# Transposes and values ahead of the value projection in a retention and expert layer

## The chip, the cores and the metric

The kernel runs on one core of one Trainium2 chip. The metric is the device time in microseconds (us), the median of several runs.

## The reference

Input is x, 8 sequences of 1024 tokens with 128 channels, all in float32. The first half of the layer is a retention block (attention without softmax, with a decay mask), the second half a mixture of 8 experts of which each token uses 2. Cut to what is computed:

```
q, k, v, g = x @ wq, x @ wk * 16**-0.5, x @ wv, x @ wg     # 8 heads, key 16, value 32
qr, kr     = rotary(q), rotary(k)
qk         = (qr @ kr.T) * decay_mask                        # causal
qk         = qk / max(|sum of a row of qk|, 1)
out        = qk @ v;  out = out * rsqrt(mean(out**2) + eps)
h1         = layernorm(x + (silu(g) * out) @ wo)
logits     = h1 @ router.T;  the best 2 of 8 experts, softmax weights over the two
y          = sum over the two of w * (silu(h1 @ gate.T) * (h1 @ up.T)) @ down.T
result     = layernorm(h1 + y)
```

## The kernel before

**Stages.** `setup` loads and splits the weights. `attention` computes the retention block, h1, the logits and the routing, and scatters the rows of h1 to a scratch tensor in device memory, sorted by pair of experts. `experts` takes these rows in tiles of 128 through the two experts of their pair and scatters the result to the output. The change is in `attention` alone.

**Tiling.** The retention block goes by chunks of 128 tokens; two chunks are a pair, and there are 32 pairs (NPAIR), four to a sequence. Two pairs are a group of 512 tokens, 16 groups (GROUPS). Within a chunk the masked product of q and k is computed directly; what earlier chunks contribute comes through a state of 128 x 66 that is multiplied by the decay from chunk to chunk.

**Order.** Each engine has its own instruction list, written by hand as a loop over steps n from -3 to 36 (`steps`, L441). In step n TensorE works for several pairs at once: it projects q, k, v and the gate of pair n+2, computes the scores (q times k) of pair n+1 and the values (scores times v) of pair n. An even step also has the output projection (L625) and the logits (L646) of older groups, an odd step the transposes of h1 (L636) and of the roots (L605). The engines wait for each other only through counting semaphores, and each takes its own list strictly in order, so a wait holds all that stands behind it.

The parts that the change and the prediction speak of:

- `project_qk` (L503) and `rotate` (L864): TensorE writes q and k of pair n+2 to the PSUM bank ps_qk; VectorE multiplies them with cosine and sine in two instructions (L869, L870); GpSimd adds the two to qk_tok (L807), once TensorE's `update` of this step is done.
- `transpose_qk` (L572): four transposes of qk_tok back into ps_qk. ScalarE's `upper_qk` (L715) makes four copies of them in SBUF: q for the even and the odd heads, k, and q.
- `project_v` (L514), `read_v` (L703), `project_gate` (L524), `read_gate` (L710): v and the gate of pair n+2 go through one PSUM bank, ps_vg, one behind the other. So the gate waits until ScalarE has copied v, and v waits until VectorE has read what `update` put into the same bank (semaphore kv_read).
- `update` (L533): products of k and v for the state, sums of k, and the sums of squares of the values of the pair before, all into ps_vg; VectorE's `read_update` (L902) takes them out and makes the new state.
- `scores` (L560), and on VectorE four times `causal` (L920), the mask.
- `values` (L579): 32 matmuls of the masked scores with v (L587), and up to 32 of the state with q (L599), into ps_o. ScalarE squares them (`square`, L728); VectorE multiplies them with the gate (`gate_values`, L931).
- `project_logits` (L646): 8 columns per matmul, into the bank ps_t beside the output projection, so it waits until VectorE has added that projection to x (resid, L961). ScalarE's `read_logits` (L758).
- `spread` (ScalarE, L741), `spread_root` (TensorE, L605) and `scale_values` (VectorE, L937): in odd steps the inverse roots of a group are spread over the head columns, transposed in two parts and multiplied in. The second part waits until VectorE has used the first.
- On VectorE an even step also has the inverse root in 13 small links (L146 to L155) woven between the masks, and LayerNorm (L160 to L173). GpSimd follows with LayerNorm's own inverse root (L819).
- The router works in batches of 16 chunks in the steps that `batch_at` (L446) names. For the first three batches: the first choice at the end of VectorE's steps 12, 20, 28; the second one step later; in steps 14, 22 and 30 TensorE's `prefix` (L253, L254, L257) behind the values, ScalarE's exponential behind the gate's copy (L244) and VectorE's weights. GpSimd scatters four chunks in each of the four steps after that (L292).

The lines that stand in TensorE's step behind the scores, which are those the change reorders:

```
if ahead:
    project_v(n + 2)
if not odd:
    project_logits(n)
if ahead:
    transpose_qk(n + 2)
if main:
    values(n)
```

Of the kernel before, what the change touches and what calls it, by code (L numbers as in the profile page):

```python
# [112 lines left out]
def wait(eng, sem, value):  # L113

    if isinstance(value, int) and value <= 0:
        return
    eng.wait_ge(sem, value)
# [255 lines left out]
def attention(nc, st, sb, ps, sem, args, T):  # L373
# [102 lines left out]
    with nc.Block() as block:  # L476
# [20 lines left out]
        def _(pe):  # L497
            def three_pass(out, w_hi, w_lo, x_hi, x_lo, first=True, last=True):
                pe.matmul(out, w_hi, x_hi, start=first, stop=False)  # L499
                pe.matmul(out, w_hi, x_lo, start=False, stop=False)  # L500
                return pe.matmul(out, w_lo, x_hi, start=False, stop=last)  # L501
# [12 lines left out]
            def project_v(n):  # L514
                i = n % 2
                wait(pe, gate_read, n)
                wait(pe, kv_read, n - 1)
                for c in range(2):
                    x = slice(c * P, (c + 1) * P)
                    mm = three_pass(ps_vg[:, c * V:(c + 1) * V], xT_hi[i][:, x], xT_lo[i][:, x],  # L520
                                    T["wall_hi"][:, 2 * D:2 * D + V], T["wall_lo"][:, 2 * D:2 * D + V])
                mm.then_inc(v_proj, 1)
# [49 lines left out]
            def transpose_qk(n):  # L572
                pe.wait_ge(qktok_done, n + 1)
                for k in range(4):
                    mm = pe.transpose(ps_qk[:, k * P:(k + 1) * P],
                                      qk_tok[n % 2][:, k % 2, (k // 2) * D:(k // 2 + 1) * D], ident)
                mm.then_inc(qkT_done, 1)
# [79 lines left out]
            def body(n):  # L657
                main, front, ahead = within(n, NPAIR), within(n + 1, NPAIR), within(n + 2, NPAIR)
                odd = n % 2 == 1
                if ahead:  # L660
                    project_qk(n + 2)
                if not odd:
                    project_out(n)
                if 0 <= n <= NPAIR:
                    update(n)
                if front:
                    scores(n + 1)
                if main and odd:
                    transpose_h1(n)
                if ahead:  # L670
                    project_v(n + 2)
                if not odd:
                    project_logits(n)
                if ahead:
                    transpose_qk(n + 2)
                if main:
                    values(n)
                batch = batch_at(n, 2)
                if batch:
                    pe.wait_ge(lg_read, tail(n)[2] + 1)  # L680
                    batch.prefix(pe, ps_t, ident)
                if odd:
                    spread_root(n, 0)
                if ahead:
                    project_gate(n + 2)
                if odd:
                    spread_root(n, 1)
                if not main and odd:
                    transpose_h1(n)
# [4 lines left out]
        @block.scalar  # L694
        def _(act):
            def upper_x(n):
                j = n % 2
                act.wait_ge(xT_loaded[j], 16 * (n // 2 + 1))
                wait(act, gate_proj, n - 1)
                wait(act, xlo_done, n - 1)  # L700
                act.activation(xT_hi[j][:], xT[j][:], ACT.Copy).then_inc(xhi_done, 1)

            def read_v(n):  # L703
                act.wait_ge(v_proj, n + 1)
                wait(act, o_done, n - 3)
                wait(act, kv_done, n - 3)
                act.activation(v32[n % PAIRS][:, :, :, 0:2 * HD],  # L707
                               ps_vg[:].rearrange("p (c g x) -> p c g x", c=2, g=4), ACT.Copy).then_inc(v_read, 1)

            def read_gate(n):  # L710
                act.wait_ge(gate_proj, n + 1)
                wait(act, og_done, n - 3)
                act.activation(gateT[n % PAIRS][:], ps_vg[:], ACT.Silu).then_inc(gate_read, 1)

            def upper_qk(n):  # L715

                act.wait_ge(qkT_done, n + 1)
                wait(act, o_done, n - 3)
                wait(act, kv_read, n - 3)
                q = ps_qk[:, 0:2 * P].rearrange("p (c i) -> p c i", c=2)  # L720
                k = ps_qk[:, 2 * P:].rearrange("p (c i) -> p c i", c=2)
                for par in range(2):
                    act.activation(q_par[n % PAIRS][:, :, par, :], q, ACT.Copy, scale=par_mask[par]).then_inc(qk_read, 1)
                wait(act, scores_done, 4 * (n - 1))
                act.activation(k32[n % 2][:], k, ACT.Copy).then_inc(qk_read, 1)
                act.activation(q32[n % PAIRS][:], q, ACT.Copy).then_inc(qk_read, 1)

            def square(n):  # L728
                act.wait_ge(o_done, n + 1)
                wait(act, kv_done, n)  # L730
                act.activation(o_sq[n % 2][:], ps_o[:], ACT.Square).then_inc(osq_done, 1)  # L731

            def shift_and_scale(n):
                g = tail(n)[1]
                if within(g, GROUPS):
                    act.wait_ge(ln_r_done, 2 * (g + 1))
                    for c in range(4):
                        act.activation(T["h1"][:, 4 * g + c, 0:D], resid[:, c, :], ACT.Identity, scale=ln_r[:, c:c + 1],
                                       bias=ln_shift[:, c:c + 1]).then_inc(h1_done, 1)

            def spread(n, part):  # L741
                g = tail(n)[0]
                if within(g, GROUPS):
                    act.wait_ge(rms_chain, RMS_LINKS * (g + 1))
                    wait(act, rT_done, 2 * g + part - 1)
                    r = rms_r[:, part * 2 * H:(part + 1) * 2 * H].rearrange("p (h o) -> p h o", o=1)
                    act.activation(rms_wide[part][:].rearrange("p (h d) -> p h d", d=HD),
                                   r.broadcast_to([P, 2 * H, HD]), ACT.Copy, scale=float(HD) ** 0.5
                                   ).then_inc(spread_done, 1)

            def upper_h1(n):
                g = tail(n)[1]
                if within(g, GROUPS):
                    act.wait_ge(h1T_done, g + 1)
                    wait(act, lg_done, g)
                    act.activation(h1T[:], ps_t[:], ACT.Copy).then_inc(h1T_read, 1)

            def read_logits(n):  # L758
                g = tail(n)[2]
                if within(g, GROUPS):  # L760
                    act.wait_ge(lg_done, g + 1)
                    act.activation(T["logits"][:, g * 4 * E:(g + 1) * 4 * E], ps_t[:, LOGITS_AT:LOGITS_AT + 4 * E],
                                   ACT.Copy).then_inc(lg_read, 1)

            def body(n):
                main, ahead = within(n, NPAIR), within(n + 2, NPAIR)
                odd = n % 2 == 1
                if main and odd:
                    shift_and_scale(n)
                if within(n + 3, NPAIR):  # L770
                    upper_x(n + 3)
                if main and odd:
                    upper_h1(n)
                if odd:
                    spread(n, 0)
                if ahead:
                    read_v(n + 2)
                if not odd:
                    read_logits(n)
                else:  # L780
                    spread(n, 1)
                if ahead:
                    upper_qk(n + 2)
                if main:
                    square(n)
                if ahead:
                    read_gate(n + 2)
                if not main and odd:
                    shift_and_scale(n)
                    upper_h1(n)  # L790
                batch = batch_at(n, 2)
                if batch:
                    batch.exponential(act)
                if 0 <= n < 4:
                    act.wait_ge(T["wide_loaded"], 16)
                    part = slice(n * GT, (n + 1) * GT)
                    act.activation(T["wide_hi"][:, part], T["wide"][:, part], ACT.Copy).then_inc(wide_read, 1)
            steps(body)
            routers[-1].exponential(act)

# [545 lines left out]
```

## Time and profile before

| | |
|---|---|
| median of 3 runs | 708.92 us (708.77 to 712.05) |
| the profiled execution | 710.88 us |
| its span, first to last instruction | 709.1 us |
| mean granted TensorE clock | 0.876 |
| busy: TensorE (PE) | 545.2 us, 77% |
| busy: VectorE (DVE) | 447.8 us, 63% |
| busy: ScalarE (ACT) | 282.7 us, 40% |
| busy: GpSimd (POOL) | 272.0 us, 38% |
| data moved by the DMA queues | 29.29 MB, mean 41 GB/s |

The profile is of one execution. An engine is busy while an instruction of its own runs; register, branch and semaphore instructions don't count. The ends of matmuls are modelled, and matmuls overlap: the time from the start of one group to the start of the next says more than a group's own duration. The granted clock is what the throttle let TensorE have: 1.00 is 2.4 GHz, 0.50 is 1.2 GHz. The pairs run from about 20 to 462 us, the last groups and the routing until about 505, the experts after that.

### The profile page before, as it was taken

The numbers are of one execution on the slowest core, as the hardware profiler recorded it, in microseconds if no ns is written. First come the engines' busy times: TensorE is split into PE (matmuls) and PEld (weight loads), VectorE is DVE, ScalarE is ACT, GpSimd is POOL, SyncE is SP. The second block draws the span as 40 slices with busy tenths as digits, with TensorE's granted clock in tenths as the row PEclk, the third lists the DMA queues.
The fourth block names the chain that finished last, engine by engine and source line by source line (L and its number), as shares of the span: only waits on it lengthen the run. The fifth ranks groups of instructions, "written<-read, shape, count | busy, mean of one in ns | idle before, by whom it ended". The sixth has DMA issues, their size and how long they took to land. (4 is left out here: it accounts for less than half of the span.)

```text
span 709.1 us, 17032 instructions
## 1 busy us (share of the span) xinstructions
PE 545.2 (77%) x6014; PEld 474.3 (67%) x6014; DVE 447.8 (63%) x1494; ACT 282.7 (40%) x658; POOL 272.0 (38%) x320
## 2 busy tenths in 40 slices
PE   2889789889878898888888986952039999999930
PEld 1777678678666786776676875752039989888830
DVE  2576865765786657767577667575217777777830
ACT  3533424334324343352532522321025676676640
POOL 2231311211212355111343410247401777777774
PEclk9999989889898898989899889885559999999975
DMA  4210100100001111100011000101443222222000
GB/s 155 80 32 10 31 24 9 31 24 9 24 11 32 36 39 40 31 10 24 25 39 46 17 17 1 33 23 46 112 95 82 66 78 69 75 68 61 31 18 0
DMA packets 36801, 29.29 MB, mean 41 GB/s; under 512 B 5948, under 2 KB 34119, under 8 KB 36464
## 3 DMA queue, kind: packets, MB, share of 16 engines
q1 hardware_dynamic: 29616, 18.73, 9.5%
q0 software_dynamic: 4992, 8.54, 3.7%
q10 hardware_dynamic: 2112, 0.95, 0.7%
q8 instruction: 50, 0.82, 0.5%
q14 instruction: 31, 0.25, 0.1%
HBM read 17.70 MB, written 12.31 MB: 42 GB/s over the span
## 5 line engine op out<-in xcount | busy, mean ns | idle before, releaser
L807 POOL TENSOR_TENSOR qk_tok<-rot_a,rot_b 128x512 f32<-128x512 f32 x32 | 40.5, 1267 | 213.0 <-PE ps_vg L556 152.1
L1196 POOL DMA_INDIRECT out_y<-yo,hx x92 | 90.9, 988 | 33.1 <-issue 32.8
L926 DVE TENSOR_TENSOR s<-ps_s,consts 128x512 f32<-128x512 f32 x128 | 83.0, 680 | 0.7 <-PE ps_s L567 0.7
L292 POOL DMA_INDIRECT scratch<-h,row x64 | 63.1, 985 | 33.2 <-issue 18.6
L707 ACT ACTIVATE v<-ps_vg 128x512 f32<-128x512 f32 x32 | 19.2, 600 | 141.8 <-PE ps_vg L501 141.8
L1242 DVE SCALAR_TENSOR_TENSOR a_sb<-g_sb,hx,ps_gu 128x128 f32<-128x128 f32 x184 | 55.2, 341 | 29.1 <-ACT g_sb L1167 29.1
L1091 PE MATMUL ps_gu<-wide_hi,hT_hi 128*128 x184 | 60.1, 327 | 1.6 <-DVE hT_lo L1232 1.6
L1112 PE MATMUL ps_y<-down,aT 128*128 x368 | 50.4, 280 | 10.9 <-ACT aT L1172 10.4
L819 POOL TENSOR_TENSOR ln_r<-ln_v,minus_half 128x4 f32<-128x4 f32 x16 | 16.5, 1033 | 103.3 <-DVE ln_v L173 103.2
L1112 PEld LDWEIGHTS ps_y<-down,aT 128*128 128x128 f32 x368 | 44.7, 191 | 15.2 <-issue 14.9
L1167 ACT ACTIVATE g_sb<-ps_gu 128x256 f32<-128x256 f32 x92 | 34.8, 378 | 46.5 <-PE ps_gu L1093 46.1
L1093 PE MATMUL ps_gu<-wide_hi,hT_lo 128*128 x184 | 52.0, 283 | 0.0
L1092 PE MATMUL ps_gu<-wide_lo,hT_hi 128*128 x184 | 51.9, 282 | 0.0
L935 DVE TENSOR_TENSOR og<-ps_o,gateT 128x512 f32<-128x512 f32 x32 | 22.0, 687 | 43.5 <-ACT o_sq L731 43.5
L499 PE MATMUL ps_vg<-wall_hi,xT_hi 128*128 128x256 f32 x64 | 21.7, 339 | 33.7 <-DVE qk_sum L879 33.7
L587 PE MATMUL ps_o<-s,v 128*32 128x128 f32 x1024 | 47.4, 344 | 0.0
L653 PE MATMUL ps_t<-rw,h1T 128*128 128x8 f32 x128 | 26.3, 334 | 27.4 <-DVE resid L961 26.7
L653 PEld LDWEIGHTS ps_t<-rw,h1T 128*128 128x128 f32 x128 | 25.2, 293 | 30.6 <-issue 29.5
L1159 ACT ACTIVATE yo<-z,ln_s,ln_r 128x128 f32<-128x128 f32 x92 | 37.9, 483 | 13.8 <-POOL ln_s L1188 13.7
L499 PEld LDWEIGHTS ps_vg<-wall_hi,xT_hi 128*128 128x128 f32 x64 | 13.0, 203 | 43.2 <-issue 43.2
L943 DVE TENSOR_TENSOR gated<-og,ps_t 128x512 f32<-128x512 f32 x30 | 20.6, 687 | 33.6 <-PE ps_t L621 33.6
L587 PEld LDWEIGHTS ps_o<-s,v 128*32 128x32 f32 x1024 | 34.8, 137 | 8.2 <-issue 6.2
(166 smaller groups left out, 1547.0 us busy)
## 6 DMA issues: line engine op xcount, KB each, us to landing
hx<-scratch SPq DMA_DIRECT2D x92, 66.0 KB, 1.9
xT<-in_xT SPq DMA_DIRECT2D x32, 128.0 KB, 2.8
x_tok<-in_x SPq DMA_DIRECT2D x16, 256.0 KB, 2.9
out_y<-yo,hx POOLq DMA_INDIRECT x92, 2.3
wide<-in_gu SPq DMA_DIRECT2D x1, 1024.0 KB, 4.8
down<-in_dp SPq DMA_DIRECT2D x1, 1024.0 KB, 6.9
scratch<-h,row POOLq DMA_INDIRECT x64, 2.4
scratch<-pad SPq DMA_DIRECT2D x15, 66.0 KB
```

The costliest lines, as they stand in the source:

```text
L292: pool.indirect_dma_start(self.T["scratch"], bass.IndirectOffsetOnAxis(ap=self.T["row"][:, c:c + 1], axis=0), self.T["h1"][:, c, :], None, ...
L587: mm = pe.matmul(ps_o[32 * g:32 * g + 32, (2 * par + c) * P:(2 * par + c + 1) * P], v32[n % PAIRS][:, c, g, par * HD:(par + 1) * HD], s32[ ...
L653: mm = pe.matmul(ps_t[:, LOGITS_AT + c * E:LOGITS_AT + (c + 1) * E], h1T[:, c * P:(c + 1) * P], T["rw"][:], start=True, stop=True)
L807: pool.tensor_tensor(qk_tok[n % 2][:].rearrange("p c d -> p (c d)"), rot_a[:], rot_b[:], ALU.add).then_inc(qktok_done, 1)
L926: dve.tensor_tensor(s32[(n + 1) % 2][g][:].rearrange("p (r i) -> p r i", i=P), ps_s[g][:].rearrange("p (r i) -> p r i", i=P), causal_mask, ...
L1091: pe.matmul(out, hi, w_hi, start=True, stop=False)
L1092: pe.matmul(out, hi, w_lo, start=False, stop=False)
L1093: mm = pe.matmul(out, lo, w_hi, start=False, stop=True)
L1112: mm = pe.matmul(ps_y[q % 2][:, 2 * (r % 2) + j, :], aT[r % 2][:, j, k, :], T["down"][:, ds(experts_of[2 * r + j][k], D)], start=(k == 0), ...
L1159: act.activation(yo[q % YO][:, c, :], z[q % 2][:, c, :], ACT.Identity, scale=ln_r[q % 2][:, c:c + 1], bias=ln_shift[q % 2][:, c:c + 1]).th ...
L1196: pool.indirect_dma_start(args["out"], bass.IndirectOffsetOnAxis(ap=hx[q % HX][:, c, D + 2:D + 3].bitcast(I32), axis=0), yo[q % YO][:, c, ...
L1242: ins = dve.scalar_tensor_tensor(out=a_sb[s % 3][:, k, :], in0=g_sb[s % 3][:, k, :], scalar=h[:, D + k:D + k + 1], in1=ps_gu[s % 3][:, k, ...
```

## The change

In TensorE's step the transposes of q and k of pair n+2 and the values of pair n move ahead of the value projection of pair n+2; the logits of an even step come behind that projection. In ScalarE's step the copy of v and the copy of the logits move behind the copies of q and k and behind the square; the second spread of an odd step, which stood between them, thereby comes directly behind the first. No instruction is added, removed or altered, and the lists of VectorE, GpSimd and SyncE stay.

```diff
@@ TensorE
                 if main and odd:
                     transpose_h1(n)
                 if ahead:
+                    transpose_qk(n + 2)
+                if main:
+                    values(n)
+                if ahead:
                     project_v(n + 2)
                 if not odd:
                     project_logits(n)
-                if ahead:
-                    transpose_qk(n + 2)
-                if main:
-                    values(n)
                 batch = batch_at(n, 2)
@@ ScalarE
                 if odd:
                     spread(n, 0)
-                if ahead:
-                    read_v(n + 2)
-                if not odd:
-                    read_logits(n)
-                else:
+                if odd:
                     spread(n, 1)
                 if ahead:
                     upper_qk(n + 2)
                 if main:
                     square(n)
+                if ahead:
+                    read_v(n + 2)
+                if not odd:
+                    read_logits(n)
                 if ahead:
                     read_gate(n + 2)
```

## Rows read from the trace of the kernel before

**Rows 1.** Windows: stretch, length, busy us and instructions by engine, PEclk, DMA, GB/s

```profile
40.00:440.00 400.00, 344.24 (x4290) 288.21 (x4290) 274.88 (x823) 150.48 (x344) 106.98 (x118) 0.89 0.08 25
...
128.00:130.00 2.00, 1.66 (x8) 1.69 (x9) 1.97 (x8) 0.00 (x0) 0.00 (x0) 0.50 0.14 31
...
226.00:228.00 2.00, 0.00 (x0) 0.00 (x0) 2.00 (x6) 0.70 (x2) 1.54 (x2) 1.00 0.00 0
```

**Rows 2.** Timeline of TensorE: start us, us, line, group, count, [idle before <-releaser]

```profile
71.44 1.15 PE L567 MATMUL ps_s<-q_par,k 32*128 32x256 f32 x16
...
80.46 1.15 PE L567 MATMUL ps_s<-q_par,k 32*128 32x256 f32 x16
...
86.05 0.60 PE L575 MATMUL ps_qk<-consts,qk_tok 128*128 128x128 f32 x4
...
97.34 1.15 PE L567 MATMUL ps_s<-q_par,k 32*128 32x256 f32 x16
...
102.05 1.03 PE L653 MATMUL ps_t<-rw,h1T 128*128 128x8 f32 x8 [1.57 <-DVE resid L961]
...
123.62 1.15 PE L567 MATMUL ps_s<-q_par,k 32*128 32x256 f32 x16
...
125.82 0.36 PE L499 MATMUL ps_vg<-wall_hi,xT_hi 128*128 128x256 f32 x1 [1.05 <-DVE qk_sum L879]
...
128.34 1.85 PE L653 MATMUL ps_t<-rw,h1T 128*128 128x8 f32 x8 [1.57 <-DVE resid L961]
...
138.04 1.15 PE L567 MATMUL ps_s<-q_par,k 32*128 32x256 f32 x16
...
140.25 0.36 PE L499 MATMUL ps_vg<-wall_hi,xT_hi 128*128 128x256 f32 x1 [0.48 <-DVE qk_sum L879]
...
141.04 0.60 PE L575 MATMUL ps_qk<-consts,qk_tok 128*128 128x128 f32 x4
...
143.59 0.66 PE L621 MATMUL ps_t<-consts,rms_wide 128*128 128x128 f32 x4
...
150.76 1.15 PE L567 MATMUL ps_s<-q_par,k 32*128 32x256 f32 x16
...
217.16 1.09 PE L253 MATMUL ps_t<-consts 128*128 128x476 f32 x2
...
438.75 1.15 PE L567 MATMUL ps_s<-q_par,k 32*128 32x256 f32 x16
```

**Rows 3.** Timeline of GpSimd

```profile
79.40 1.05 POOL L819 TENSOR_TENSOR ln_r<-ln_v,minus_half 128x4 f32<-128x4 f32 x1 [5.80 <-DVE ln_v L173]
...
83.27 1.27 POOL L807 TENSOR_TENSOR qk_tok<-rot_a,rot_b 128x512 f32<-128x512 f32 x1 [1.32 <-DVE rot_b L870]
...
123.84 1.26 POOL L807 TENSOR_TENSOR qk_tok<-rot_a,rot_b 128x512 f32<-128x512 f32 x1 [10.62 <-PE ps_vg L556]
...
246.84 1.04 POOL L819 TENSOR_TENSOR ln_r<-ln_v,minus_half 128x4 f32<-128x4 f32 x1 [5.87 <-DVE ln_v L173]
...
252.66 0.97 POOL L292 DMA_INDIRECT scratch<-h,row  x1 [0.30 <-issue]
```

**Rows 4.** Timeline of ScalarE, the copy of v in step 8

```profile
126.81 0.60 ACT L707 ACTIVATE v<-ps_vg 128x512 f32<-128x512 f32 x1 [8.04 <-PE ps_vg L501]
```

**Rows 5.** Timeline of VectorE

```profile
80.09 0.19 DVE L155 SCALAR_TENSOR_TENSOR rms_r<-rms_t,rms_r 128x32 f32<-128x32 f32 x1
...
80.80 1.19 DVE L155 SCALAR_TENSOR_TENSOR rms_r<-rms_t,rms_r 128x32 f32<-128x32 f32 x1
...
191.01 0.28 DVE L215 TENSOR_REDUCE top<-logits 128x16 f32<-128x128 f32 x1
...
192.94 0.69 DVE L869 TENSOR_TENSOR rot_a<-ps_qk,cos 128x512 f32<-128x512 f32 x1
...
225.10 0.69 DVE L869 TENSOR_TENSOR rot_a<-ps_qk,cos 128x512 f32<-128x512 f32 x1
...
449.02 0.69 DVE L935 TENSOR_TENSOR og<-ps_o,gateT 128x512 f32<-128x512 f32 x1 [3.04 <-ACT o_sq L731]
```

## The prediction

> **What bounds the kernel now.** The windows come first: from 40 to 440 us, in which steps 2 to 29 run, TensorE is busy 344 of 400 us, VectorE 275, ScalarE 150, GpSimd 107, at a mean granted clock of 0.89 [rows 1]. So TensorE's queue is the one to read. Two steps make a cycle: the even one carries the output projection, LayerNorm and the logits, the odd one the roots and h1's transposes. The scores start at 123.62 in step 8, 138.04 in step 9 and 150.76 in step 10 [rows 2]: 14.42 + 12.72 = 27.14 us, and the even step is the long one. In it TensorE stops twice: after the scores, until VectorE has read the last product out of ps_vg (the value projection starts 2.20 after the scores, 1.05 of it idle), and ahead of the logits, until VectorE has added resid (1.57 idle at 128.34) [rows 2]. By then the clock is down: 0.50 at 128 to 130, the 1.2 GHz level [rows 1], and the 8 logits take 1.85 us, where the group of step 6 took 1.03 [rows 2]. Neither the transposes nor this pair's values need what is waited for, and VectorE in turn stands still until those values are squared. What the kernel does without the second wait can be read too: step 4 has no logits and lasts 9.02 (71.44 to 80.46), but step 5 then lasts 16.88 [rows 2], because VectorE has fallen behind. That pair of steps is nearly the changed kernel, and the sum is built on it.
>
> **The change part by part.** No instruction is added or removed, no DMA is touched, and the orders of GpSimd, SyncE and VectorE stand. S is the start of the scores in the even step.
>
> 1. *Transposes behind the scores.* They need qk_tok alone. GpSimd starts it 0.22 after S (123.84) for 1.26 [rows 3]; with 0.05 for the signal, S+1.53. Transposes and values take 143.59 − 141.04 = 2.55 at full clock [rows 2], so the value projection can start at S+4.1, when VectorE has long left ps_vg. What follows the scores starts 0.67 earlier than today's 2.20.
>
> 2. *Logits behind it.* The projection takes 0.79 (140.25 to 141.04) and ends at S+4.9; resid was there for logits at S+4.72 (128.34) [rows 2]. The second wait goes.
>
> 3. *The new exposure.* The gate's projection needs ps_vg emptied. ScalarE begins its copy 0.99 after the value projection starts (125.82, 126.81) and takes 0.60 [rows 2, 4]; with 0.05, the gate can start 1.64 after, which is 0.85 behind the projection's last issue. Transposes and values covered that. In even steps the logits do (0.9, from the group of 1.03): price 0. In odd steps the first root covers some 0.4 of it, and the second root already waits for VectorE's gated product, so it moves little: I take 0.12, between 0 and 0.44. In steps −1 to 3, which have no logits, it is open: 0.85 − 0.67 = 0.18 each, **0.9 us** for the five.
>
> 4. *ScalarE's order.* The copy of v now stands behind the four copies of q and k and behind the square. The values end at S+4.1, the square some 0.75 later, at S+4.9; the projection's result comes at S+5.1. So the copy isn't late: 0. The other end is one square, 0.6, on the gate.
>
> TensorE's even step is then 9.02 − 0.67 + 0.9 (logits) + 0.45 (half the state products are missing in step 4) = 9.7 us. But VectorE's chain from S to the end of rotate stays, without its pause. In step 5 qk_tok starts at 83.27, S+11.83 [rows 3], and 1.0 of that is a link of the inverse root that took 1.19 instead of 0.19 [rows 5] beside GpSimd's split of the weights. So in other cycles qk_tok starts at S+10.83, and the odd transposes at S+10.83 + 1.27 + 0.05 = S+12.15. From there step 9 needs 9.72 to the next S (141.04 to 150.76) [rows 2]; with the projection behind them, 0.79, and the 0.12, 10.63. **A plain cycle is 22.8 us** instead of 27.14; there are three, from steps 6, 8 and 10.
>
> The others: the cycle from step 4 with that split, 23.8. From steps 12, 20, 28 the router's first choice is on VectorE ahead of rotate, 191.01 to 192.94 [rows 5]: 24.7. From steps 14 and 22 prefix, gate, exponential and weights come ahead of it, 217.16 to 225.10, 7.94 [rows 2, 5]. The prefix waits for the logits to be read, S+6.3; rotate starts at S+14.25, qk_tok 1.35 later: 15.6 + 1.32 + 10.63 = 27.55. From steps 16, 18, 24, 26 GpSimd has four scatters behind its LayerNorm work, which starts at S+7.96 (79.40) whatever TensorE does; from there they take 246.84 to 252.66 + 0.97, 6.79, until S+14.75 [rows 3]. qk_tok is behind them in the queue: transposes at S+16.2, a cycle of 26.9.
>
> Sum from 71.44 to 438.75 (367.3 now, thirteen cycles) [rows 2]: 23.8 + 3×22.8 + 3×24.7 + 2×27.55 + 4×26.9 = 329.0, a gain of 38.3. Less 0.9. In step 30 VectorE waits 3.04 for the square [rows 5] and a little for the prefix: 3.5 gained (0 to 4.4). Together 40.9.
>
> 5. *The clock.* In plain cycles TensorE's longest stops are some 0.7 ahead of the odd transposes and 0.5 ahead of the gate. From 226 to 228 it did nothing at all and the clock stayed at 1.00 [rows 1]; none is taken there. In the four scatter cycles it has only h1's transposes between S+10.8 and S+16.2: there it falls. The price is step 5's, 86.05 to 97.34: 11.29 for what step 9 did in 9.72 [rows 2], so 1.57; I take 1.7. The five router cycles idle 2.5 to 3 us; I take 7 falls in 10. 6.8 + 6.0 = 12.8 is given back. Bounds: 0, and 14×1.7 = 24 if it falls once in each cycle.
>
> **Gain 40.9 − 12.8 = 28 us.** The profiled execution took 710.88 (span 709.1 and 1.8 around it), 2 above the median of 708.92. What follows the pairs starts as much earlier: the last scatters and the table hang on them. 708.92 − 28 = **681 us**.
>
> A row and a rule part over VectorE and GpSimd, and VectorE is what sets the new cycle. GpSimd's inverse root of LayerNorm (79.40, 1.05 long) ran beside a link of VectorE's with two operands in SBUF (80.09), which took 0.19 as ever; the weight split held one for 1.0 [rows 3, 5]. The Trainium skill, "SBUF — State Buffer" (section "SBUF: two separate sides"), says that the two share a pair of ports as a lock: whichever starts first keeps it for its whole instruction, and the other stands, also when VectorE merely reads two operands from SBUF. By that rule the LayerNorm root, which the change puts beside these links in each cycle, would hold one of them. Of the split the trace agrees, of the root it doesn't.
>
> **Rivals.**
> - *The clock falls in every odd step*, as it has an idle, h1's transposes, an idle, transposes. For: 128 to 130 was low after just such a thin stretch. Against: 226 to 228 [rows 1]. Five more falls of 1.7 and some 3 for longer ones: gain 17, 692 us.
> - *GpSimd holds VectorE*, once in each cycle for about the 1.05 of its root: 14×1.0, gain 14, 695 us. For: the link of 1.19. Against: the link of 0.19 [rows 5].
> - *No clock falls*: 668 us.
> - *Nothing moves*, because GpSimd or a load sets the end. Against: GpSimd idles 293 of 400 us [rows 1]. 709 us.
> - *Slower*: the clock is low through most of each cycle, because the dense work (projection, values, gate) stands in one block and the thin work (logits, update's columns of 4 and 8, h1) in another. It decides from 27.14 − 22.8 = 4.3 us lost per cycle, two and a half falls of 1.7. With four falls 6.8 is lost: 14×2.5 = 35 slower, 744 us; with three, 14×0.8 = 11, 720 us. For: at 128 to 130 it was low while TensorE was busy 1.66 of 2 us [rows 1]. Against: there is less idling in all.
>
> **Chances.** Forecast (gain 20 to 36) 0.52; clock in each odd step 0.15; GpSimd holds VectorE 0.10; no falls 0.10; nothing 0.05; slower 0.08. Faster by over 0.5% (3.5 us, about what a measurement of this kernel can tell from no change) 0.87, within it 0.05, slower by more 0.08. Range: 665 (no falls, and some) to 700 (the two rivals with a small gain, and some); the likeliest case alone 673 to 689.
>
> **What would show it.** Right: 9.5 to 10 us between the scores of an even step and the next, some 13 from odd to even; no value projection waiting for qk_sum; qk_tok waiting for rot_b in most odd steps; TensorE waiting for qk_tok some 0.4 in even and 0.7 in odd steps, over 4 in steps 17, 19, 25 and 27; a mean clock above 0.93 over the pairs. Wrong: even steps above 11 us, a gate that waits for v over 0.9, links of 1.2 in plain cycles, or half clock in them.

## The result

The changed kernel takes 685.12 us (median of 4 runs, 682.06 to 687.09), the kernel before, run beside it, 709.96 us (4 runs, 708.77 to 712.05). The ratio is 0.964 with a 95% interval of 0.960 to 0.969: 24.8 us faster. A second set on another chip gave 683.97 against 708.7, a ratio of 0.966 (0.963 to 0.969); it also left the second profile of this kernel that some lines below come from.

The profiled execution took 687.09 us, with a span of 685.3; before it was 710.88 and 709.1. So 23.8 us of span are to be explained. These are the windows, over the same 400 us as in [rows 1] (length, then busy us and instructions of TensorE, its weight loads, VectorE, ScalarE and GpSimd, granted clock, DMA share, GB/s), with two short ones in step 17.

```profile
40.00:440.00 400.00, 344.41 (x4572) 286.63 (x4570) 287.30 (x887) 160.90 (x359) 113.64 (x125) 0.96 0.09 26
...
236.00:238.00 2.00, 0.00 (x0) 0.00 (x0) 1.24 (x3) 0.21 (x1) 1.69 (x3) 1.00 0.10 34
240.00:242.00 2.00, 2.00 (x37) 1.52 (x40) 0.00 (x0) 1.39 (x4) 1.69 (x2) 0.50 0.33 105
```

TensorE is busy for the same 344 us, but gets 4572 instructions done in them instead of 4290, and VectorE 887 instead of 823. The granted clock has risen from 0.89 to 0.96: part of the busy time before was spent at the lower level, as with the logits at 128.34 [rows 2]. Busy time alone would have shown no change at all.

The timeline of TensorE in steps 8, 9 and 10, which answers to [rows 2], and in step 17:

```profile
123.01 1.15 PE L567 MATMUL ps_s<-q_par,k 32*128 32x256 f32 x16
124.55 0.66 PE L575 MATMUL ps_qk<-consts,qk_tok 128*128 128x128 f32 x4 [0.39 <-POOL qk_tok L807]
126.72 0.39 PE L499 MATMUL ps_vg<-wall_hi,xT_hi 128*128 128x256 f32 x1
127.73 1.03 PE L653 MATMUL ps_t<-rw,h1T 128*128 128x8 f32 x8
128.62 0.36 PE L499 MATMUL ps_vg<-xT_hi,wall_hi 128*128 128x256 f32 x1
132.51 1.15 PE L567 MATMUL ps_s<-q_par,k 32*128 32x256 f32 x16
...
135.22 0.66 PE L575 MATMUL ps_qk<-consts,qk_tok 128*128 128x128 f32 x4 [0.48 <-POOL qk_tok L807]
139.49 0.39 PE L499 MATMUL ps_vg<-xT_hi,wall_hi 128*128 128x256 f32 x1 [0.25 <-ACT v L707]
145.91 1.15 PE L567 MATMUL ps_s<-q_par,k 32*128 32x256 f32 x16
...
238.95 1.12 PE L575 MATMUL ps_qk<-consts,qk_tok 128*128 128x128 f32 x4 [4.41 <-POOL qk_tok L807]
```

Both stops of the even step are gone. The value projection at 126.72 has no bracket, so TensorE came to it without an idle gap; the logits at 127.73 have none either, and take 1.03 us instead of 1.85. From 123.01 to 132.51 the even step lasts 9.50 us, where it lasted 14.42. The odd one lasts 13.40, a little more than the 12.72 of before: TensorE now waits in it for qk_tok. The last line is another kind of step: there TensorE waits 4.41 us for qk_tok, and the four transposes behind it run in 1.12 us instead of 0.66, at half clock, as the window from 240 to 242 says.

What is waited for over the same 400 us (who waits <- for whom: us in total, times, longest):

```profile
PE ps_qk L575 <- POOL qk_tok L807: 38.6, 29, 4.4
POOL qk_tok L807 <- DVE rot_b L870: 35.4, 10, 6.6
```

The waits for qk_sum and resid are no longer among the large ones; the longest of TensorE's are for qk_tok now, and GpSimd in turn waits for VectorE's rotation in ten steps. That points to the chain through VectorE as the new bound, except where GpSimd itself is late. It is an inference here; the experiment that shortens this chain is the last one.

Counted from scores to scores, in us of the profiled executions. A cycle is two steps, named by its even one; "predicted" is the sum on record, without its allowance for clock falls.

| cycle from step | before | predicted | after | clock fell after |
|---|---|---|---|---|
| 4 | 25.90 | 23.8 | 25.40 | yes |
| 6, 8, 10 | 26.28, 27.14, 27.56 | 22.8 each | 22.91, 22.90, 22.90 | no |
| 12, 20 | 28.47, 28.48 | 24.7 each | 26.45, 26.41 | yes |
| 28 | 28.46 | 24.7 | 24.87 | no |
| 14, 22 | 32.02, 34.12 | 27.55 each | 27.52, 27.49 | no |
| 16, 18 | 27.48, 27.77 | 26.9 each | 29.61, 28.48 | yes |
| 24, 26 | 25.96, 27.67 | 26.9 each | 28.34, 29.45 | yes |
| all thirteen | 367.3 | 329.0 | 342.7 | 7 of 13 |

In the last column the clock fell where windows of 2 us within the cycle show it at or near 0.50; before the change they do so in every one of the thirteen.

Thirteen cycles give 24.6 us. Up to step 4 the kernel is 3.3 later than before (74.70 against 71.44), and behind step 30 it is 2.5 shorter (267.9 against 270.35). 24.6 − 3.3 + 2.5 = 23.8, the whole difference of the spans.

### The profile page after: what moved, and what is told of

It is laid out like the page before. It is cut to its first block and busy times, and to the rows that moved or that the text cites. A ratio compares the mean times of both kernels' runs of the same rounds, so it can differ in the third digit from the quotient of the medians.

```text
span 685.3 us, 17032 instructions
## 1 busy us (share of the span) xinstructions
PE 528.3 (77%) x6014; PEld 458.9 (67%) x6014; DVE 442.7 (65%) x1494; ACT 285.6 (42%) x658; POOL 271.7 (40%) x320
## 5 line engine op out<-in xcount | busy, mean ns | idle before, releaser
L723 ACT ACTIVATE q_par<-ps_qk,consts 128x256 f32<-128x256 f32 x64 | 26.8, 471 | 133.5 <-PE ps_qk L575 133.5
L819 POOL TENSOR_TENSOR ln_r<-ln_v,minus_half 128x4 f32<-128x4 f32 x16 | 16.5, 1033 | 102.8 <-DVE ln_v L173 102.8
L575 PE MATMUL ps_qk<-consts,qk_tok 128*128 128x128 f32 x128 | 23.9, 315 | 42.5 <-POOL qk_tok L807 42.5
L575 PEld LDWEIGHTS ps_qk<-consts,qk_tok 128*128 128x128 f32 x128 | 15.1, 154 | 53.4 <-POOL qk_tok L807 53.4
L587 PE MATMUL ps_o<-s,v 128*32 128x128 f32 x1024 | 40.1, 305 | 0.0
L738 ACT ACTIVATE h<-resid,ln_shift,ln_r 128x128 f32<-128x128 f32 x64 | 26.3, 481 | 29.4 <-POOL ln_shift L821 29.4
L1186 POOL TENSOR_TENSOR ln_r<-ln_v,minus_half 128x4 f32<-128x4 f32 x23 | 24.3, 1057 | 33.6 <-DVE ln_v L173 33.4
L1091 PEld LDWEIGHTS ps_gu<-wide_hi,hT_hi 128*128 128x128 f32 x184 | 35.7, 194 | 2.9 <-issue 2.0
L567 PE MATMUL ps_s<-q_par,k 32*128 32x256 f32 x512 | 37.6, 408 | 0.0
```

The costliest lines, as they stand in the source:

```text
L575: mm = pe.transpose(ps_qk[:, k * P:(k + 1) * P], qk_tok[n % 2][:, k % 2, (k // 2) * D:(k // 2 + 1) * D], ident)
L587: mm = pe.matmul(ps_o[32 * g:32 * g + 32, (2 * par + c) * P:(2 * par + c + 1) * P], v32[n % PAIRS][:, c, g, par * HD:(par + 1) * HD], s32[ ...
L1091: pe.matmul(out, hi, w_hi, start=True, stop=False)
L1186: pool.tensor_tensor(ln_r[i][:], ln_v[i][:], T["minus_half"][:], ALU.pow).then_inc(ln_r_done, 1)
```

## The experiments

Theory: TensorE's even step loses its two stops, its cycle is then set by VectorE's chain from the scores to the next rotation, the scatters on GpSimd stretch four cycles, and the clock falls where these waits are long. The rivals were that a single edit does all the work, that GpSimd's small operations hold VectorE, and that the clock decides.

### The changed kernel once more

> The changed kernel itself, beside the others on one chip, so that differences of a few microseconds can be read. 683 to 687 us, a ratio of 0.962 to 0.967 to the kernel before.

Measured: 683.97 us (682.89 to 686.81), a ratio of 0.9656. All cycles repeat within 0.1 us (22.91, 22.90, 22.90 for steps 6, 8, 10), and so do the seven falls. Only the time up to step 4 differs, 73.53 against 74.70.

### The fill in the old order

In steps −2 and −1 there is no pair to work on yet, so there are no values between the transposes and the value projection. The edit gives these two steps the old order, on TensorE and on ScalarE:

```diff
+                filling = n < 0
+                if filling and ahead:
+                    project_v(n + 2)
                 if ahead:
                     transpose_qk(n + 2)
                 if main:
                     values(n)
-                if ahead:
+                if not filling and ahead:
                     project_v(n + 2)
...
+                if filling and ahead:
+                    read_v(n + 2)
                 if ahead:
                     upper_qk(n + 2)
                 if main:
                     square(n)
-                if ahead:
+                if not filling and ahead:
                     read_v(n + 2)
```

> Only the fill steps (n below 0) get the old order on TensorE and ScalarE; from step 0 on all is as changed. Theory (fill): in steps -2 and -1 the value projection ran beside the making of qk_tok before and is pushed behind it now, which made the scores of step 0 start at 33.65 instead of 28.94; undone, they start near 29, and the time is 4 to 5 us below the changed kernel, ratio about 0.958. Rival (that late start is the load of the inputs or a cold clock, not the order): scores of step 0 stay at 33 or later, time as the changed kernel.

Measured: 680.21 us (679.59 to 681.79), against 683.97 for the changed kernel on the same chip: 3.8 us. The timeline of TensorE in the changed kernel (its second profile), steps −2 to 0:

```profile
17.01 1.11 PE L575 MATMUL ps_qk<-consts,qk_tok 128*128 128x128 f32 x4 [2.72 <-POOL qk_tok L807]
...
28.38 0.39 PE L499 MATMUL ps_vg<-xT_hi,wall_hi 128*128 128x256 f32 x1 [1.26 <-ACT v L707]
...
32.48 0.71 PE L567 MATMUL ps_s<-q_par,k 32*128 32x256 f32 x8
```

and in this experiment:

```profile
17.08 1.11 PE L575 MATMUL ps_qk<-consts,qk_tok 128*128 128x128 f32 x4 [1.45 <-POOL qk_tok L813]
...
29.14 1.15 PE L567 MATMUL ps_s<-q_par,k 32*128 32x256 f32 x16
```

The transposes start at 17 us in both, since they hang on the first qk_tok. In the old order the value projection runs inside that wait, which leaves 1.45 of it; in the new one TensorE stands through 2.72 and has the projection still to do. Then the gate waits for the copy of v, which on ScalarE now stands behind four copies of q and k: 1.26 us in step −1, with nothing to cover it. Step 0's scores start 3.3 us earlier with the old order. Not all of that is waiting, as the clock is down behind the gate in the changed kernel:

```profile
30.00:32.00 2.00, 2.00 (x23) 1.60 (x23) 0.94 (x2) 0.69 (x2) 0.00 (x0) 0.50 0.00 0
```

From the projection of q and k to the scores it takes 2.93 us (29.55 to 32.48), where this experiment, at full clock, takes 1.88 (27.26 to 29.14). So at least 1.0 of the 3.3 us goes with the clock, and the rest with the waits. The gain is just short of the 4 to 5 us expected. The loss of steps −2 and −1 is in no term of the prediction.

### The logits moved alone

The value projection stays first; only the logits go behind the values:

```diff
                 if ahead:
+                    project_v(n + 2)
+                if ahead:
                     transpose_qk(n + 2)
                 if main:
                     values(n)
-                if ahead:
-                    project_v(n + 2)
                 if not odd:
                     project_logits(n)
```

On ScalarE the copy of v goes back to its old place, and the copy of the logits stays behind the square.

> Half of the change: the value projection stays ahead of the transposes and values (with its copy at its old place on ScalarE), only the logits and their copy go behind the values. Theory (the second wait, for resid, was nearly all of it; VectorE sets the new cycle): fill and short steps as before (scores of step 4 near 71.4), plain cycles 23.3 instead of 22.9 us, scatter cycles about 1 shorter; 679 to 682 us, ratio 0.956 to 0.960, no worse than the whole change. Rival (both waits count alike, the projection's wait for the key sums is half of the gain): plain cycles 25 us or more, 692 us or more.

Measured: 686.73 us (684.98 to 690.63), a ratio of 0.9698 (0.9659 to 0.9737). The fill is as before and the plain cycles are 23.24, 23.37 and 23.23 us, as expected. But the total is 5 us above the expectation's upper end, and its cycle from step 14 takes 32.72 where the changed kernel takes 27.52. Against the experiment before this one, which has the old order in the fill too, it is 6.5 us slower: that is what the other move, that of transposes and values, is worth. TensorE's timeline of that experiment in step 8 and in step 15:

```profile
121.86 0.36 PE L499 MATMUL ps_vg<-wall_hi,xT_hi 128*128 128x256 f32 x1 [1.06 <-DVE qk_sum L879]
...
212.49 0.55 PE L499 MATMUL ps_vg<-wall_hi,xT_hi 128*128 128x256 f32 x1 [2.77 <-DVE qk_sum L879]
```

and its windows (columns as above):

```profile
40.00:440.00 400.00, 344.97 (x4515) 290.32 (x4513) 283.97 (x878) 156.85 (x356) 111.04 (x123) 0.93 0.09 26
195.00:197.00 2.00, 1.67 (x8) 1.71 (x9) 1.97 (x8) 0.01 (x1) 0.29 (x1) 0.50 0.00 0
213.00:215.00 2.00, 2.00 (x14) 1.67 (x16) 1.74 (x3) 0.85 (x2) 1.70 (x2) 0.50 0.33 103
```

The first stop of the old kernel, for qk_sum, is still there at each value projection, and in step 15 it is 2.77 us. The clock stands at 0.50 from 195 to 197 and again from 213 to 215, inside one cycle. Moving the logits alone is worth nearly the whole gain of a plain cycle (27.1 to 23.3; the other move brings it to 22.9). Most of what the other move is worth lies elsewhere, and without it the clock is 0.93 instead of 0.96. Why it falls there and not in the whole change was not taken apart further.

### The transposes and values moved, the logits kept ahead

The opposite half: logits first, then transposes, values and value projection.

```diff
+                if not odd:
+                    project_logits(n)
                 if ahead:
                     transpose_qk(n + 2)
                 if main:
                     values(n)
                 if ahead:
                     project_v(n + 2)
-                if not odd:
-                    project_logits(n)
```

On ScalarE the copy of the logits is back at its old place, and the copy of v stays behind the square.

> The other half: transposes and values go ahead of the value projection, but the logits stay ahead of all three, with their copy on ScalarE. Theory: TensorE now has nothing at all between the scores and resid (3.6 us), and projection and gate's wait come on top, 0.79 + 0.85 per even step: plain cycles about 28.5 to 29 us, 728 to 735 us, slower than the kernel before. Rival (moving the projection is what gains): faster than before, about 700 us.

Measured: 721.64 us (720.87 and 722.4), a ratio of 1.0177 (1.0151 to 1.0203): 1.8% slower than before, and some 6 us better than expected. The plain cycles take 29.13, 27.86 and 28.07 us. TensorE's timeline in its step 8:

```profile
126.48 1.15 PE L567 MATMUL ps_s<-q_par,k 32*128 32x256 f32 x16
...
131.20 1.85 PE L653 MATMUL ps_t<-rw,h1T 128*128 128x8 f32 x8 [3.58 <-DVE resid L961]
...
142.10 1.15 PE L567 MATMUL ps_s<-q_par,k 32*128 32x256 f32 x16
```

The two stops of before have become one of 3.58 us with everything behind it, and the logits run at half clock. The even step takes 15.62 us, against 14.42 before and 9.50 with the whole change. So the first move gains only when the logits leave too.

### TensorE's order alone

TensorE's order is the new one; ScalarE keeps the old one, in which v's copy comes ahead of the copies of q and k.

```diff
                 if odd:
                     spread(n, 0)
-                if odd:
+                if ahead:
+                    read_v(n + 2)
+                if not odd:
+                    read_logits(n)
+                else:
                     spread(n, 1)
                 if ahead:
                     upper_qk(n + 2)
                 if main:
                     square(n)
-                if ahead:
-                    read_v(n + 2)
-                if not odd:
-                    read_logits(n)
```

> TensorE's new order with ScalarE's old one: the copy of v and, in even steps, of the logits come ahead of the four copies of q and k and of the square, although their matmuls now end last. Theory: the copies of q and k and the gate's copy come late, TensorE waits for them before project_qk and update: even steps some 11 instead of 9.5 us, plain cycles 23.8 to 24.4 instead of 22.9, 693 to 700 us. Rival (ScalarE has room, its order doesn't matter): as the changed kernel, 684 us.

Measured: 712.36 us (median of 8, 702.95 to 715.1). Over the six shortest the ratio is 0.9997 (0.9958 to 1.0036), and with all eight the median is 0.5% above the kernel before: no change that can be told, and some 12 us above the expectation. Where the clock held, in the cycles from steps 6 and 10, they take 24.34 and 24.36 us, as expected; where it fell, as in the one from step 8, 28.79. TensorE in the step from 126.86:

```profile
131.59 1.03 PE L653 MATMUL ps_t<-rw,h1T 128*128 128x8 f32 x8
...
134.27 0.35 PE L499 MATMUL ps_qk<-wall_hi,xT_hi 128*128 128x256 f32 x1 [0.85 <-ACT q L726]
...
139.35 2.09 PE L567 MATMUL ps_s<-q_par,k 32*128 32x256 f32 x16
```

and its windows:

```profile
132.00:134.00 2.00, 1.43 (x12) 1.22 (x11) 1.97 (x10) 1.54 (x6) 0.00 (x0) 1.00 0.60 177
136.00:138.00 2.00, 2.00 (x11) 2.00 (x11) 1.59 (x5) 1.76 (x5) 0.20 (x1) 0.50 0.04 12
```

With the old order ScalarE waits in its queue for a value projection that TensorE now does late, and its copies of q and k wait behind that. The projection that needs their buffer free starts after an idle of 0.85 us. The direct price is 1.45 us per cycle (24.35 against 22.90), the larger one is that the clock is down at 136, and then even the scores take 2.09 instead of 1.15. The trace is of the longest of the eight, 715.1 us. The runs are 12 us apart, as they would be if the number of falls differed from run to run; only the one has a trace, so that is not shown. What stands is that without ScalarE's new order the change gains nothing.

### The scatters ahead of LayerNorm's root

On GpSimd, the four scatters of a step are issued before the root of LayerNorm and its shift, not behind them.

```diff
+                for lag in range(3, 7):
+                    batch = batch_at(n, lag)
+                    if batch and 4 * (lag - 3) < batch.n:
+                        batch.scatter(pool, 4 * (lag - 3), 4 * (lag - 2))
                 if n % 2 == 0:
                     summed = tail(n)[1]
...
-                for lag in range(3, 7):
-                    batch = batch_at(n, lag)
-                    if batch and 4 * (lag - 3) < batch.n:
-                        batch.scatter(pool, 4 * (lag - 3), 4 * (lag - 2))
```

> The changed kernel, with GpSimd's four scatters of an even step ahead of its LayerNorm root instead of behind it. Theory (in the cycles from steps 16, 18, 24, 26 the scatters hold qk_tok back to S+14.8, TensorE idles 4.4 and its clock falls): qk_tok is on time, no fall there, the four cycles go from 29.6, 28.5, 28.3, 29.4 to 23 or 23.4 each, 23 us less; behind step 30 GpSimd's queue gets up to 5 shorter as well. 655 to 662 us, ratio 0.925 to 0.935. Rival (the scatters slow VectorE wherever they run, or the clock falls in these cycles anyway): the four cycles stay above 26, 670 us or more.

Measured: 659.37 us (657.33 to 660.46), a ratio of 0.929 (0.9256 to 0.9323): 25 us less than the changed kernel. GpSimd's timeline of the changed kernel in step 16:

```profile
230.82 1.04 POOL L819 TENSOR_TENSOR ln_r<-ln_v,minus_half 128x4 f32<-128x4 f32 x1 [5.86 <-DVE ln_v L173]
...
232.74 1.03 POOL L292 DMA_INDIRECT scratch<-h,row  x1 [0.59 <-issue]
...
236.62 0.97 POOL L292 DMA_INDIRECT scratch<-h,row  x1 [0.30 <-issue]
237.60 1.29 POOL L807 TENSOR_TENSOR qk_tok<-rot_a,rot_b 128x512 f32<-128x512 f32 x1
```

and of this experiment in the same step:

```profile
226.51 0.97 POOL L292 DMA_INDIRECT scratch<-h,row  x1 [0.30 <-issue]
228.37 1.04 POOL L823 TENSOR_TENSOR ln_r<-ln_v,minus_half 128x4 f32<-128x4 f32 x1 [0.88 <-DVE ln_v L173]
...
231.23 1.27 POOL L807 TENSOR_TENSOR qk_tok<-rot_a,rot_b 128x512 f32<-128x512 f32 x1 [1.54 <-DVE rot_b L870]
```

In the first fence GpSimd idles 5.86 us ahead of the root and then issues the scatters while qk_tok is wanted; qk_tok starts without a gap as the last one ends. In the second the scatters fill the idle time, 0.88 of it is left, and qk_tok waits 1.54 for VectorE, as in a plain cycle. The four cycles fall from 29.61, 28.48, 28.34 and 29.45 to 22.94, 23.00, 22.93 and 22.93, with no clock fall in them. That is 24.1 us. It is nearly the whole gain of 24.6, but two other terms cancel in it: against the second profile of the changed kernel the start is 1.2 earlier and the end behind step 30 is 2.2 shorter, while the cycle from step 28, in which the edit moves nothing, now has a clock fall and takes 27.63 instead of 24.87. The experiment also splits what the four cycles cost in the change: TensorE waited 4.41 us in each of them against 0.48 in a plain odd step, 3.9 for the queue; the cycles exceed 22.9 by 5.4 to 6.7, which leaves 1.5 to 2.8 that goes with the low clock.

### Both mends, and then VectorE's share

First the fill in the old order and the scatters early together.

> Both edits together: old order in the fill steps, scatters early. Theory: the two gains are in different stretches and add, 3.5 below the kernel with the scatters alone: 652 to 658 us, ratio about 0.923. Rival (they overlap): no better than the scatters alone.

Measured: 654.43 us (653.73 to 655.45), a ratio of 0.9227 (0.9199 to 0.9255). The two add up: 4.9 below the scatters alone. The cycle from step 4 has no clock fall here and takes 23.85 us instead of 25.40, which neither edit aimed at.

Then, on top, VectorE's router work is taken off the way to the rotation. In steps 0 to 29 the first choice and the weights and rows run one step later, in front of the first scaling of values, where VectorE waits anyway:

```diff
+                deferred = batch_at(n, 1) if 0 <= n < NPAIR - 2 else None
+                if deferred:
+                    dve.wait_ge(lg_read, deferred.last // 4)
+                    deferred.first_choice(dve)
+                deferred = batch_at(n, 3) if 0 <= n < NPAIR - 2 else None
+                if deferred:
+                    deferred.weights(dve)
+                    deferred.row(dve)
                 scale_values(0)
...
-                batch = batch_at(n, 2)
+                batch = batch_at(n, 2) if n + 1 >= NPAIR - 2 else None
...
-                batch = batch_at(n, 0)
+                batch = batch_at(n, 0) if n + 1 >= NPAIR - 2 else None
```

> As the kernel with both edits, and on VectorE the first choice of the router's first three batches is moved from the end of the even step to the odd step behind the masks, and the weights and rows of the first two from the even step to the next odd one, at the same place, where VectorE waits for the roots. Theory (VectorE's chain from the scores to the end of rotate sets the new cycle): cycles from steps 12, 20, 28 go from 26.4, 26.4, 24.9 to about 23.9, those from 14 and 22 from 27.5 to 24.8; together 10 us, 643 to 649 us. Rival (TensorE's own work and its waits set the cycle): these cycles stay within 1 us of where they are, 652 to 658 us.

Measured: 639.83 us (638.72 to 641.72), a ratio of 0.9021 (0.8989 to 0.9052), which beats both kernels: 69 us below the one before. TensorE's odd transposes in the cycle from step 12, with both mends alone:

```profile
176.11 0.66 PE L575 MATMUL ps_qk<-consts,qk_tok 128*128 128x128 f32 x4 [2.41 <-POOL qk_tok L813]
```

and with the router's work moved:

```profile
173.55 0.66 PE L575 MATMUL ps_qk<-consts,qk_tok 128*128 128x128 f32 x4 [0.47 <-POOL qk_tok L813]
```

The wait of 2.41 us is down to that of a plain cycle. The cycles from steps 12 and 20 take 23.60 instead of 26.40 and 26.34, the one from 28 takes 25.22 instead of 27.58, and those from 14 and 22 take 25.60 and 25.57 instead of 27.51 and 27.49. The time is 14.6 us below both mends alone, where 10 were expected, and below the expected range. Part of that is the clock. In the cycles from 12 and 20 it fell before and doesn't now; the same cycle without a fall took 24.87 in the changed kernel (step 28), so some 1.3 of each 2.8 us is the shorter chain and 1.5 the fall that is gone. In the one from 28 it still falls, and 23.9 is missed by 1.3. That the first choice on VectorE set these cycles is shown by moving it. The cycles from 14 and 22 were expected at 24.8 and end 0.8 above it. In step 15 the odd transposes no longer wait for anything:

```profile
199.36 0.63 PE L575 MATMUL ps_qk<-consts,qk_tok 128*128 128x128 f32 x4
```

TensorE now idles only 1.3 of the 25.6 us of this cycle, so its own list sets the time there, and no longer VectorE's chain.

## Why the prediction was right, and where its terms were off

The forecast was 681 us, a gain of 28; the gain is 24.8. The mechanism came out as it was worked out. In the profiles the span shrank by 23.8 where the sum had 28.1, and the 4.3 us between them are 2.4 ahead of step 4, 0.9 in the thirteen cycles and 1.0 behind step 30, all on one side. The 0.9 is in part luck, as the clock below shows.

**Steps 1 and 2, the two stops.** Even steps of 9.7 us were forecast, and 9.50 to 9.72 measured; odd ones of some 13, and 13.2 to 13.4. Plain cycles: 22.8 forecast, 22.90 or 22.91 measured, in all three. The chain behind the number holds link by link. With S at 123.01, qk_tok of the odd step starts at S+10.88 where S+10.83 was forecast, the odd transposes at S+12.21 for S+12.15, and the next scores come 10.69 after them for 10.63. The transposes were to wait some 0.4 in even steps (0.39) and 0.7 in odd ones (0.48). The two experiments that do one move each show that the moves depend on each other: the logits alone give 23.3, the transposes and values alone 27.9 to 29.1.

**Step 3, the gate behind v.** Hidden in even steps by the logits, as said: the gate at 128.62 has no idle. In odd steps 0.25 was measured for 0.12. The term for the steps without logits, 0.9 us for five steps, is the one that failed. It counted only the gate's wait and took the 0.67 from the earlier start as there in every step. In steps −2 and −1 there are no values to stand in front; the value projection had been running in the wait for the first qk_tok, and lost that place. Step 0's scores start at 33.65 instead of 28.94, 4.7 us late, and the old order in two steps gives back 3.8 of the whole time. Steps 1 and 2 lost 0.27 each, near the 0.18 of the sum. The changed kernel is only 3.3 late at step 4 because its cycle from step 2 is 1.75 shorter, which no term had either: before, the clock was at 0.50 from 60 to 62, in step 3, and in the changed kernel it doesn't fall there.

**Step 4, ScalarE's order at nothing.** Right: in the plain cycles the only wait of TensorE's for v is that 0.25. What was not worked out is what the old order would have cost. It is no detail of the change: without it the gain is nil.

**The other cycles.** 24.7 was forecast for the router's first choice, and 24.87 measured where the clock held (step 28); 27.55 for prefix, gate and weights, and 27.52 and 27.49 measured. For the four scatter cycles the place was right: TensorE was to wait over 4 us, and waited 4.41. Their working adds up to S+16.07 and 26.7 us, where S+16.2 and 26.9 were put down; the trace has S+16.17.

**Step 5, the clock.** It fell in all four scatter cycles, as forecast; in two of five router cycles, where the sum took seven in ten; in the one from step 4, where it took none; and in no plain cycle. The sizes were off. The cycle from step 12 against the one from 28 gives 26.45 − 24.87 = 1.6 for a fall, and the one from step 4 against the same cycle without a fall in a later experiment gives 25.40 − 23.85 = 1.55, both near the 1.7 that was taken. In the scatter cycles the time from the odd transposes to the next scores is 13.44, 12.25, 12.18 and 13.27 us, where 135.22 to 145.91 takes 10.69: 2.75, 1.6, 1.5 and 2.6. Together the seven falls cost some 13.0 us, against 12.8 in the sum. That the totals agree is luck: the sum had 7.5 falls of one size, put partly in other cycles. And the rows that the sum was built on could not say where one comes: ahead of the odd transposes TensorE waits 2.42 us in the cycles from steps 12, 20 and 28 alike, and the clock fell in the first two and held in the third. With the other cycles close to the forecast, the thirteen took 342.7 us, against 329.0 + 12.8 = 341.8.

**Behind step 30.** 3.5 was forecast, 2.5 measured in the one profile; in the second profile of the same kernel (681.8 − 416.2 = 265.6 against 270.35) it was 4.8, outside the bounds of 0 to 4.4. Two profiles of one kernel differ by 2.3 us there, so the size of this term is not settled.

**The rivals.** That the clock falls in every odd step is out: none in the cycles from steps 6, 8, 10, 14, 22 and 28. That it doesn't fall at all is out too. That GpSimd's root of LayerNorm holds VectorE once in each cycle is out too. In the changed kernel a link of the inverse root lies inside the root in each of the 14 even steps from 4 to 30, and takes 0.19 every time. The root in step 8:

```profile
131.05 1.02 POOL L819 TENSOR_TENSOR ln_r<-ln_v,minus_half 128x4 f32<-128x4 f32 x1 [5.87 <-DVE ln_v L173]
```

and VectorE beside it, with its state operation in two steps:

```profile
131.74 0.19 DVE L155 SCALAR_TENSOR_TENSOR rms_r<-rms_t,rms_r 128x32 f32<-128x32 f32 x1
...
134.12 1.10 DVE L900 TENSOR_SCALAR state<-kv_sum,consts 128x66 f32<-128x66 f32 x1
...
233.92 0.25 DVE L900 TENSOR_SCALAR state<-kv_sum,consts 128x66 f32<-128x66 f32 x1
```

The link at 131.74 lies inside the root's 1.02 us and takes 0.19, as ever. The state operation takes 1.10 at 134.12, where GpSimd adds qk_tok (133.89, for 1.27), and 0.25 at 233.92, in the gap between the scatters that start at 232.74 and 234.08. So a large elementwise operation of GpSimd goes with a stretched one on VectorE, and the small root doesn't. That hold of some 0.85 us is in the kernel before as well (1.03 at 138.55, 0.25 at 140.02), so it is no loss by the change. The Trainium skill, "SBUF — State Buffer" (section "SBUF: two separate sides"), has the lock hold for the whole of any GpSimd instruction that uses the shared ports; the trace agrees for qk_tok's addition and not for the root. The slower rival needed three falls in each cycle and found seven in thirteen, and that nothing moves is out by the time.

## What to carry to other kernels

An instruction that waits in an in-order queue costs all that stands behind it: put work that needs nothing ahead of it, but move every waiting group, since one of two moves alone here cost 13 us. Let the queue of the engine that reads the results follow the new order, and price the first steps of a pipeline separately, as the work that covers a wait in the middle isn't there yet. Then ask what is late next: here it was four scatters behind an idle wait on GpSimd and the router on VectorE, and mending those gave 39 us, more than the change itself.

## What the runs showed of the hardware

The clock's fall isn't told by idle time alone. In the kernel before, the timeline of TensorE has this line at the end of the idle window of [rows 1]:

```profile
228.31 0.35 PE L499 MATMUL ps_vg<-wall_hi,xT_hi 128*128 128x256 f32 x1 [2.76 <-DVE qk_sum L879]
```

A stop of 2.76 us, and the matmul behind it still takes 0.35 us, at full clock. In the changed kernel the stop of 4.41 us ends at half clock. The window from 236 to 238 still shows 1.00, but a narrow one shows that the fall came inside the stop, 0.7 us or so before its end:

```profile
238.50:238.75 0.25, 0.00 (x0) 0.00 (x0) 0.00 (x0) 0.00 (x0) 0.25 (x1) 0.50 0.00 0
```

And in the experiment with TensorE's order alone the clock was down from about 135, behind stops of 0.40 and 0.85 us since the scores at 126.86, with the eight thin logits between them. Nor does the same stop always do the same. These are the odd transposes in step 29, behind the same wait, first in the changed kernel and then with the scatters early:

```profile
406.74 0.66 PE L575 MATMUL ps_qk<-consts,qk_tok 128*128 128x128 f32 x4 [2.42 <-POOL qk_tok L807]
...
380.12 1.11 PE L575 MATMUL ps_qk<-consts,qk_tok 128*128 128x128 f32 x4 [2.42 <-POOL qk_tok L807]
```

The first run at full clock and the second at half. What decides between the two is not shown by any run here. In a forecast such a stop is to be given a chance of a fall, with a range for its price.

What a fall costs goes with how long the clock then stays down. Behind the transposes at 238.95 it is down until about 245, and that cycle lost 2.75 us; behind those at 350.93, which wait just as long and run at half clock too, it is back soon after 354, and that cycle lost 1.5:

```profile
242.00:244.00 2.00, 2.00 (x33) 1.50 (x30) 0.00 (x0) 0.14 (x1) 1.39 (x3) 0.50 0.21 68
244.00:246.00 2.00, 1.75 (x11) 1.51 (x11) 0.25 (x1) 1.05 (x2) 0.55 (x1) 0.74 0.11 36
...
352.00:354.00 2.00, 2.00 (x37) 1.52 (x40) 0.00 (x0) 1.39 (x4) 1.68 (x2) 0.50 0.30 99
354.00:356.00 2.00, 2.00 (x40) 1.76 (x37) 0.00 (x0) 0.60 (x1) 1.41 (x2) 0.94 0.22 74
```

At the very start of a profile the granted clock is not to be relied on: the window from 16 to 18 us reads 1.00 in the second profile of the changed kernel, and the transposes in it, at 17.01, take 1.11 us, as at half clock.
